# Two stages of attention: a softmax loop of sixteen pairs written out, and the first two pairs' row loads moved into the stage before

## The edit

1. `turns` has no loop on the device any more: all 16 pairs are written out by a loop of the program that builds the kernel, and each wait has a constant.
2. `loads` becomes `load_rows`, outside of the stage. In `attention_operands` SP now waits until the four groups of batch 0 are copied out and then issues the queries of pairs 0 and 1 and the keys of pairs 0 and 1. In `softmax_attention` SP begins with pair 2, and ACT issues no loads. The two semaphores for queries and the two for keys are made in `build`, ahead of both stages.
3. POOL's gathers of the last two pairs are chosen by the pair's number.

```diff
+def load_rows(k, eng, U, pair, i, done):
+    to = (k.queries, k.keys)[i][pair % 2]
+    b, p = divmod(pair, PAIRS)
+    for h in range(2):
+        of = slice(2 * DK * p + DK * h, 2 * DK * p + DK * (h + 1))
+        for place, part in PLACES[i]:
+            at = h * HEAD_ROWS + place
+            eng.dma_start(to[at:at + DK, :], U[i][of, part, b * SEQ:(b + 1) * SEQ]).then_inc(done, 16)
+        if i == 0:
+            at = h * HEAD_ROWS + SHIFT
+            eng.dma_start(to[at:at + PARTS, :], k.zeros[0:PARTS, :].bitcast(BF16)).then_inc(done, 16)
 def attention_operands(k, w, U, V):
+        @block.sync
+        def _(sp):
+            for i in range(2):
+                sp.wait_ge(taken_a, 2 * GB)
+                sp.wait_ge(taken_d, 2 * GB)
+                for pair in range(2):
+                    load_rows(k, sp, U, pair, i, (k.q_loaded, k.k_loaded)[i][pair])
 def softmax_attention(k, U, V, attn, gather):
-        q_loaded, k_loaded = ([sem(f"{n}_loaded{par}") for par in range(2)] for n in ("q", "k"))
+        q_loaded, k_loaded = k.q_loaded, k.k_loaded
         def turns(eng, body):
-            with eng.Fori(0, NPAIRS // UNROLL - 1, 1) as i:
-                ahead_i = eng.snap(i + 1)
-                for u in range(UNROLL):
-                    ahead.turn = ahead_i
-                    body(Step(i, UNROLL, u), Step(i, UNROLL * QC, u * QC), u, False)
-            ahead.turn = None
-            for u in range(UNROLL):
-                body(Step(None, 0, NPAIRS - UNROLL + u), Step(None, 0, (NPAIRS - UNROLL + u) * QC), u, u == UNROLL - 1)
-        def loads(eng, pair, i, done):
...
+            for pair in range(NPAIRS):
+                ahead.turn = None
+                body(Step(None, 0, pair), Step(None, 0, pair * QC), pair % 2, pair == NPAIRS - 1)
         @block.sync
         def _(sp):
-            for pair in range(NPAIRS):
-                if pair >= 2:
-                    sp.wait_ge(p_used, (pair - 1) * QC * S // G + U_FREE)
-                loads(sp, pair, 0, q_loaded[pair % 2])
-                if pair:
-                    loads(sp, pair, 1, k_loaded[pair % 2])
+            for pair in range(2, NPAIRS):
+                sp.wait_ge(p_used, (pair - 1) * QC * S // G + U_FREE)
+                load_rows(k, sp, U, pair, 0, q_loaded[pair % 2])
+                load_rows(k, sp, U, pair, 1, k_loaded[pair % 2])
-                    if pair.turn is None:
+                    if pair.number >= NPAIRS - UNROLL:
-            loads(act, 0, 1, k_loaded[0])
 def build(nc, a, out):
+        k.q_loaded, k.k_loaded = ([whole.enter_context(nc.semaphore(f"{n}_loaded{par}")) for par in range(2)] for n in ("q", "k"))
         attention_operands(k, w, U, V)
```

## The program it belongs to

```python
q = _apply_rope(_rms_norm((x @ wq.T)...), cos, sin) / math.sqrt(HEAD_DIM)
k = _apply_rope(_rms_norm((x @ wk.T)...), cos, sin)
scores = jnp.einsum('bqhd,bkhd->bhqk', q, k)
attn = jax.nn.softmax(scores.astype(jnp.float32), axis=-1)
out = jnp.einsum('bhqk,bkhd->bqhd', attn, v).reshape(b, s, HIDDEN)
return out @ wo.T
```

## Where the time went without the edit

| | us |
|---|---|
| median of 3 runs | 2164.9 (2161.81 to 2166.25) |
| the profiled execution | 2165.1 |
| its span, first to last instruction | 2163.4 |
| operand stage, its first matmul to its last copy | 569.25 to 669.40 |
| softmax, first matmul to last reciprocal's start | 687.10 to 2142.0 |

### Its profile

How to read it: one execution, slowest core, us unless ns; L and a number is a source line. 1 busy time by engine, 2 the same in 40 slices (tenths; PEclk the granted TensorE clock), 3 DMA queues, 4 the chain that set the end, 5 groups by cost and what they waited for, 6 DMA issues and landing times. The chain is left out here.

```text
span 2163.4 us, 49583 instructions
## 1 busy us (share of the span) xinstructions
PE 1784.3 (82%) x16301; PEld 760.0 (35%) x16301; DVE 1634.5 (76%) x2868; ACT 1462.0 (68%) x2761; POOL 336.2 (16%) x620
## 2 busy tenths in 40 slices
PE   5855877409753999899899989989989998999998
PEld 4535743309531233233223323323332332333334
DVE  3733437614375899899889979979988997999992
ACT  2103555205341688788888878878888887888888
POOL 2370037171131000000000000000000000001211
PEclk9888989559875799999999989989999999999999
DMA  7013121221102001101001010110100101001001
GB/s 236 24 54 105 45 57 52 78 69 33 32 1 30 2 2 17 18 2 17 7 13 17 2 18 3 16 17 2 17 7 13 17 2 17 4 15 21 15 13 50
DMA packets 64324, 62.48 MB, mean 29 GB/s; under 512 B 10720, under 2 KB 52704, under 8 KB 64064
## 3 DMA queue, kind: packets, MB, share of 16 engines
q1 hardware_dynamic: 57728, 46.17, 9.3%
q0 software_dynamic: 6144, 12.60, 2.0%
q10 hardware_dynamic: 192, 0.39, 0.2%
HBM read 23.21 MB, written 22.94 MB: 21 GB/s over the span
## 5 line engine op out<-in xcount | busy, mean ns | idle before, releaser
L1661 DVE TENSOR_REDUCE at_tops<-bank 128x1 f32<-128x512 f32 x2048 | 1267.4, 682 | 125.9 <-PE bank L1508 95.3
L1631 ACT ACTIVATE at_probs<-bank 128x512 f32<-128x512 f32 x2048 | 1109.7, 598 | 189.7 <-PE bank L1525 149.1
L1508 PE MATMUL bank<-keys,queries 64*128 64x512 bf16 x2048 | 690.4, 394 | 37.8 <-DVE at_tops L1661 19.2
L1525 PE MATMUL bank<-queries,keys 64*128 64x512 bf16 x2048 | 659.6, 388 | 73.5 <-ACT at_probs L1631 59.5
L1539 PE MATMUL bank<-at_probs,values 128*32 128x256 f32 x8192 | 663.3, 396 | 12.2 <-ACT at_sumsT L1650 11.9
L1525 PEld LDWEIGHTS bank<-queries,keys 64*128 64x128 bf16 x2048 | 131.7, 94 | 536.8 <-ACT at_probs L1631 427.2
L1539 PEld LDWEIGHTS bank<-at_probs,values 128*32 128x32 f32 x8192 | 162.6, 108 | 333.2 <-ACT at_probs L1631 187.2
L1508 PEld LDWEIGHTS bank<-keys,queries 64*128 64x128 bf16 x2048 | 169.9, 93 | 134.1 <-DVE at_tops L1661 100.9
L1456 POOL CAST at_shift<-at_neg 128x8 bf16<-128x8 f32 x64 | 13.9, 217 | 1304.1 <-DVE at_neg L1669 1304.1
L1624 ACT ACTIVATE queries<-bank 3x512 bf16<-3x512 bf16 x128 | 75.3, 588 | 48.2 <-PE bank L1518 45.1
L669 DVE COPY ep_weights<-WB 128x642 f32 x72 | 35.7, 496 | 90.0 <-DVE ep_slots L680 46.6
(11 more groups left out here) (248 smaller groups left out, 1539.5 us busy)
## 6 DMA issues: line engine op xcount, KB each, us to landing
queries<-query_parts SPq DMA_DIRECT2D x192, 32.0 KB
keys<-key_parts SPq DMA_DIRECT2D x180, 32.0 KB
sorted_pairs<-zeros SPq DMA_DIRECT2D x16, 288.0 KB, 3.7
ep_slots<-sorted_pairs SPq DMA_DIRECT2D x6, 768.0 KB, 9.2
made_of_pairs<-ep_slots SPq DMA_DIRECT2D x6, 768.0 KB, 4.1
sorted_tokens<-zeros SPq DMA_DIRECT2D x8, 312.0 KB, 3.4
ffn_slots<-sorted_tokens SPq DMA_DIRECT2D x3, 832.0 KB, 8.0
made_of_sorted<-ffn_slots SPq DMA_DIRECT2D x3, 832.0 KB, 4.3
```

Of the source, the lines that this page charges most:

```text
L1508: nc.tensor.matmul(bank[:, M_BANK + a % R, :], queries[par][rows, at:at + P], keys[par][rows, kb * CHUNK:(kb + 1) * CHUNK], start=True, st ...
L1525: nc.tensor.matmul(bank[:, S_BANK + s % R, :], keys[par][rows, (s // 2) * P:(s // 2 + 1) * P], queries[par][rows, c * CHUNK:(c + 1) * CHUN ...
L1631: nc.scalar.activation(probs[:, s % PR, :], bank[:, S_BANK + s % R, :], ACT.Exp).then_inc(p_ready, 1)
L1661: nc.vector.tensor_reduce(tops[:, m.number % 2, other_half_of(a) * TPC + a // 2 // QC, a // 2 % QC:a // 2 % QC + 1], bank[:, M_BANK + a % ...
```

## Expected

The softmax's own pace, PE, DVE and ACT nearly full together, was taken as the bound, with jumps and a late entry added. 51.6 + 16.7 = 68.3 us off 2165.1, less 0.2 for the median: 2096.6 us, range 2090.5 to 2106.

## On the chip

Run time went down by 2.9%.

The changed kernel takes 2101.05 us (median of 4 runs, 2100.17 to 2103.07) where the kernel before takes 2165.06: a ratio of 0.9706 (95% interval 0.9694 to 0.9718), 64.0 us less. The forecast was 2096.6, in a range of 2090.5 to 2106. The profiled execution took 2101.37 us, with a span of 2099.6.

A forecast was written before the change was run, and what follows sets the result against it.

The forecast's parts named there:

- The sign, and the two gains as separate terms: Whole kernel: faster with chance 0.96, by 51.6 us in the softmax loop plus 16.7 us at its entry.
- Loop gone: Softmax pairs: without six jumps back, 55 intervals fall from 1229.7 to 1178.1 us, 51.6 us less, 8.6 a jump.
- written out, the code is longer: Softmax pairs: a longer straight run of instructions costs nothing, at most 0.02 us a chunk, 1.3 us in all.
- The engines pay in a row: Loop's jumps: each engine gets its instructions anew, pausing one after another; ACT 2.33, PE 2.49, DVE 2.46 us.
- Loads moved: Operand stage: SP issues 52 loads in 34.96 us, done at 667.5, some 1.9 us ahead of the last copy.
- 16.7 us at the entry: Softmax entry: PE starts at about 670.4 in place of 687.10, 16.7 us earlier, bounds 16.1 to 16.8.
- The rest of the entry unchanged: Softmax entry after PE's start: same work, first reciprocal 60.6 us after first maximum, clock rise moving along, 3 us either way.
- the jump is not the cause: Rival, softmax loop: pair boundaries or row loads cause the lost time, which stays; 2148.2 us, chance 0.04.
- straight code did not starve PE: Rival denied here, softmax pairs: PE waits for instruction packets of written-out code, 48 at 2 us; 2192.6 us, chance 0.03.

The follow-up runs named there:

- e1: The changed kernel with the loop of seven turns kept on all engines, so only the loads move: 2151.01 us, ratio 0.9926 to the kernel before.
- e2: The kernel before with all sixteen pairs written out and the loads left in the softmax stage: 2118.14 us, ratio 0.9775 to the kernel before.
- e6: The changed kernel with the loop kept on POOL alone: 2099.32 us, ratio 0.9693 to the kernel before.
- e9: The changed kernel with the loop on all four engines in turns of four pairs, two jumps back: 2116.38 us, ratio 0.9767 to the kernel before.
- e3: The changed kernel with the loop and its six jumps kept on PE alone: 2124.30 us, ratio 0.981 to the kernel before.
- e4: The changed kernel with the loop and its six jumps kept on ACT alone: 2128.23 us, ratio 0.9826 to the kernel before.
- e5: The changed kernel with the loop and its six jumps kept on DVE alone: 2119.72 us, ratio 0.978 to the kernel before.
- e7: The changed kernel with SP waiting for five groups in place of four ahead of its 52 loads: 2108.60 us, ratio 0.9731 to the kernel before.
- e8: The changed kernel with PE's shifts and first eight score tiles placed earlier among the entry's maxima: 2095.50 us, ratio 0.9676 to the kernel before.

## Afterwards

### Why the prediction was right, step by step

- **The sign, and the two gains as separate terms**: right. Alone they gave 48.4 and 15.5 us, forecast 51.6 and 16.7.
- **Loop gone, 51.6 us**: 48.9 measured, below the bounds of 50.5 to 52.1. The cause was right (e1, e2, e6, e9), and the step that was mis-sized is the pace of written-out code, "written out, the code is longer", costed at nothing with 1.3 us as its bound: it was 2.7. The term took the loop's 21.42, though the earlier trace rows gave 21.44 for the written-out pairs, and that alone is 1.1 us of it. The changed kernel's intervals are 1180.8 / 55 = 21.47 on average. Two of the four in each pair are slower than the others, 21.50 and 21.47 against 21.43, and two single ones, the third and the 35th, take 21.76. Without these two the pace is 21.46, so 2.1 us are the pace and 0.6 the two. The first comes with PE's written-out form: where PE alone keeps the loop (e3) the intervals between jumps are 21.41 to 21.46 but for those two, where only ACT or only DVE keeps it (e4, e5) 21.42 to 21.51. Why was not tried.
- **The engines pay in a row**: right in the rows, too simple as a sum (11.6 us alone, 8.6 together). The forecast did not need the parts: its term was read off the pulse and, as I wrote, already held the low clock.
- **Loads moved, SP done at 667.5 with 1.9 us to spare**: SP's 52 issues took 35.34 us (34.96 forecast), and 1.47 us were left. The first matmul at 0.87 us behind the last copy is 0.1 earlier than forecast. That SP was done in time was in part luck: in four of nine profiled executions it was 0.2 us late (e7's section). It cost little, 0.7 us, so the forecast did not hang on it.
- **16.7 us at the entry**: from stage end to first matmul 17.70 became 0.87, 16.8 us. On the trace's own time scale the first matmul came only 14.9 us earlier (687.10 to 672.17), since the operand stage began 0.8 us later and lasted 1.1 us longer. Not by the transfers: it was late by 1.8 us before SP issued any, at 634.49. PE's projections, the first, the seventh and the last of the eight, of the kernel before and of the changed one:

```profile
569.25 4.32 PE L1171 MATMUL bank<-wqkv,xnT 128*128 128x384 f32 x8 [5.10 <-PEq L1002]
...
631.71 5.49 PE L1171 MATMUL bank<-wqkv,xnT 128*128 128x384 f32 x8 [3.71 <-DVE op_qk L1293]
642.59 5.20 PE L1171 MATMUL bank<-wqkv,xnT 128*128 128x384 f32 x8 [4.02 <-DVE op_qk L1293]
```

```profile
570.03 4.91 PE L1195 MATMUL bank<-wqkv,xnT 128*128 128x384 f32 x8 [5.10 <-PEq L1002]
...
633.52 5.49 PE L1195 MATMUL bank<-wqkv,xnT 128*128 128x384 f32 x8 [3.64 <-DVE op_qk L1317]
644.40 5.28 PE L1195 MATMUL bank<-wqkv,xnT 128*128 128x384 f32 x8 [3.95 <-DVE op_qk L1317]
```

  The seventh and the last projection are both 1.81 us later than before, and 26.90 us remain behind the last where 26.81 remained. The eleven other profiled executions put this stage, first projection to last copy, at 98.3 to 101.2 us, with the loads in it and without (e2: 101.2): the 100.15 of the kernel before was one draw from that. The four short ones (e3, e6, e8, e9) have the clock granted at 0.72 to 0.74 on average in the stage, the changed kernel 0.70, and their sixth projection takes 4.23 to 4.25 us in place of 5.49.
- **The rest of the entry unchanged**: 60.6 us from the first maximum to the first reciprocal in both, and the granted clock rose at 714.2 in place of 729.3, with the work; from the first reciprocal on it is at 1.00.
- The miss in all, for the profiled executions: 2.7 (pace) + 0.8 + 1.1 (operand stage) - 0.1 = 4.5 us, against 2101.37 - 2096.8 = 4.6. The first three terms all lie on the slow side, together within the 6 us that the forecast allowed itself. (Its range, 2096.6 less 6 and plus 9, is 2090.6 to 2105.6, written as 2090.5 to 2106.)

Of the rivals, "the jump is not the cause" is excluded by e6 and e9, and straight code did not starve PE: no interval of the written-out run is above 21.8 us. Of the packets that this rival priced, the written-out kernel moved fewer than the loop. By the Trainium skill ("Advanced Engine Details and Errata", Control Flow Timing) the four engines' six jumps would have been worth an estimated 2.6 us; the runs put them at about 50.

### What to carry to other kernels

Find a pulse, an instruction that comes once in each piece of the work, and compare its undisturbed interval with its mean: the difference, times the count, prices whatever happens between turns, with all that follows from it. Where a device loop's body is long and its engines feed each other, a jump back can cost each of them some 2 to 3 us in a row and TensorE its clock on top, here 8.6 us in all; write the loop out, or make its turns longer. Loads that only need the first half of a stage's output can be issued inside that stage, as long as the issuing engine is done before the barrier: count its issues by their duration, since e7 shows that beyond that point nearly each microsecond is lost again, and compare with the shortest length that the stage has, not with one execution.

### What the runs showed of the hardware that was not expected

- The price of a jump depends on the engine: PE 3.3 to 4.1 us in the sequencer, ACT a pause of 2.0 to 2.4, DVE one of 2.3 to 2.9, POOL nothing that reached the time (e6).
- Prices of engines that jump alone do not add: 11.6 us against 8.6 together, 6.7 for PE and ACT (8.6 by the sum).
- A pause of 2.06 us on PE in e4 was followed by work at the lower level: eight small matmuls took 1.89 us in place of 1.07.
- Sixteen pairs written out move fewer instruction packets than the loop of two: 88 and 41 in 55 intervals against 109 and 90.
- With PE written out, the same instructions run some 0.04 us a chunk slower than with PE in the loop (e3 against e4 and e5). Two of the intervals, the third and the 35th, take 21.74 to 21.76 us in the kernels in which DVE is written out; where DVE keeps the loop (e1, e5, e9, and before) they are missing. In the changed kernel DVE stands still for 0.20 us by "issue" in each of the two, and nowhere else in the pairs:

```profile
782.32 1.89 DVE L1659 TENSOR_REDUCE at_tops<-bank 128x1 f32<-128x512 f32 x3 [0.20 <-issue]
```

Both causes are open.
